# Products of the identity with itself at layer norm 3 taken out of a two-layer gated transformer kernel

## The diff under test

The two groups of products at layer norm 3 are left out, with the constant that gave their number. The nine at the start stay.

```diff
-WARM_UP, KEEP_WARM = 9, (6, 5)
+WARM_UP = 9
@@
                 for t in range(T):
-                    keep_warm(KEEP_WARM[t], Q_BANK)
                     ln_transpose(pe, 3, t)
```

## What the kernel has to compute

```python
x = x + tanh(g_xattn[0]) * L0_xattn(layernorm(x), ctx, ...)   # mixes columns by a 512x512 attention of ctx
x = x + tanh(g_ffn[0])   * L0_ffn(layernorm(x), ...)          # SwiGLU, inner size 2048
x = x + tanh(g_xattn[1]) * L1_xattn(layernorm(x), ctx, ...)   # 16 heads of 128, keys and values from ctx
x = x + tanh(g_ffn[1])   * L1_ffn(layernorm(x), ...)          # 8 experts, the best 2 by gate logits, and a shared one

# L1_ffn
logits = xf @ gate_w
top_logits, top_idx = top_k(logits, 2)
h = gelu(einsum('nd,edh->neh', xf, w1) + b1)
out_e = einsum('neh,ehd->ned', h, w2) + b2
out = gates @ out_e + gelu(xf @ shared_w1 + shared_b1) @ shared_w2 + shared_b2
```

## The kernel as it stood

| | before |
|---|---|
| time, median of 3 runs | 332.12 us (331.36 to 334.46) |
| profiled execution, its time | 331.33 us |
| its span, slowest core (core 7) | 329.6 us |
| spans of the 8 cores | 326.4 to 329.6 us |
| mean granted TensorE clock, core 7 / others | 0.994 / 0.999 to 1.000 |
| TensorE (PE) busy | 315.5 us, 96% |
| VectorE (DVE) busy | 229.3 us, 70% |
| ScalarE (ACT) busy | 216.9 us, 66% |
| GpSimd (POOL) busy | 156.3 us, 47% |
| chain that ended last | PE 70%, DVE 10%, POOL 9%, ACT 6% |

### One profiled run, no edit

One profiled execution on the slowest core, in us unless ns is written; L12 is line 12 of the kernel. 1 busy time (PEld: TensorE's weight loads), 2 busy tenths in 40 slices (PEclk: granted clock), 3 DMA queues, 4 the chain that ended last, 5 costly groups with the idle time before them and its releaser, 6 DMA issues.

```text
span 329.6 us, 5480 instructions; the slowest of 8 cores (326.4 to 329.6 us)
## 1 busy us (share of the span) xinstructions
PE 315.5 (96%) x2005; PEld 280.7 (85%) x2005; DVE 229.3 (70%) x404; ACT 216.9 (66%) x371; POOL 156.3 (47%) x131
## 2 busy tenths in 40 slices
PE   5999999999999999998899999999999989999996
PEld 4687899988988989787799999998887879999995
DVE  2397757855654654967788888898998545966754
ACT  3387595874874874658668787787776638756641
POOL 2235786198099298464433353543414442344410
PEclk9899999999999999999999999999999999999999
DMA  7612535535626627141320312214200504475601
GB/s 166 186 64 66 147 111 191 188 84 177 198 64 190 196 65 256 64 138 64 119 66 2 127 47 84 86 42 129 66 0 4 189 19 166 137 226 172 231 13 64
DMA packets 11312, 37.92 MB, mean 115 GB/s; under 512 B 1531, under 2 KB 1787, under 8 KB 11286
## 3 DMA queue, kind: packets, MB, share of 16 engines
q1 hardware_dynamic: 11286, 37.58, 36.1%
HBM read 37.05 MB, written 0.52 MB: 114 GB/s over the span
## 4 chain that ended last, share of the span: by engine, by line
PE 70%; DVE 10%; POOL 9%; ACT 6%; issue 2%; DMA 2%; SPq 0%
PE PS L138 18%; PE PS L139 18%; PE PS L140 18%; PE PS L368 5%; PE PS L1210 4%; POOL WORK L440 3%; POOL RK L437 3%; DVE XN L947 2%; PE PS L385 2%; PE PS L1129 2%; DMA RAW<-ctx_t 2%; POOL W_lo L286 1%; PE PS L1086 1%; DVE ST L307 1%; ACT W_hi L281 1%
## 5 line engine op out<-in xcount | busy, mean ns | idle before, releaser
L286 POOL TENSOR_TENSOR W_lo<-RAW,W_hi 128x1024 fp32r<-128x1024 f32 x38 | 92.7, 2442 | 76.4 <-ACT W_hi L281 75.8
L281 ACT ACTIVATE W_hi<-RAW 128x1024 fp32r<-128x1024 f32 x68 | 71.2, 1055 | 14.1 <-PE PS L140 7.3
L138 PE MATMUL PS<-XTh,W_hi 128*128 128x256 f32 x208 | 59.3, 285 | 0.1
L140 PE MATMUL PS<-XTh,W_lo 128*128 128x256 f32 x208 | 58.8, 283 | 0.0
L139 PE MATMUL PS<-XTl,W_hi 128*128 128x256 f32 x208 | 58.8, 283 | 0.0
L286 DVE TENSOR_TENSOR W_lo<-RAW,W_hi 128x1024 fp32r<-128x1024 f32 x30 | 40.3, 1350 | 14.5 <-ACT W_hi L281 14.1
L138 PEld LDWEIGHTS PS<-XTh,W_hi 128*128 128x128 f32 x208 | 39.8, 191 | 1.1 <-DVE XTl L353 0.5
L139 PEld LDWEIGHTS PS<-XTl,W_hi 128*128 128x128 f32 x208 | 39.9, 192 | 0.6
L140 PEld LDWEIGHTS PS<-XTh,W_lo 128*128 128x128 f32 x208 | 39.8, 192 | 0.0
L368 PE MATMUL PS<-W_hi,CTX_OR_PROBS 128*128 128x512 f32 x128 | 34.9, 396 | 0.0
L692 ACT ACTIVATE PS<-PS,NB,RQ 128x512 f32<-128x512 f32 x32 | 23.9, 748 | 10.2 <-DVE NB L936 10.2
(11 more groups left out here) (159 smaller groups left out, 768.5 us busy)
## 6 DMA issues: line engine op xcount, KB each, us to landing
RAW<-wb SPq DMA_DIRECT2D x24, 512.0 KB, 4.3
RAW<-wd SPq DMA_DIRECT2D x20, 512.0 KB, 4.0
RAW<-wc SPq DMA_DIRECT2D x16, 512.0 KB, 3.3
RAW<-wkv SPq DMA_DIRECT2D x8, 512.0 KB, 5.2
RAW<-ctx_t SPq DMA_DIRECT2D x2, 256.0 KB, 4.4
X<-x SPq DMA_DIRECT2D x2, 256.0 KB, 6.5
RAW<-wa SPq DMA_DIRECT2D x1, 256.0 KB, 3.0
out<-X SPq DMA_DIRECT2D x1, 256.0 KB, 2.1
```

Of the source, the lines that this page charges most:

```text
L138: nc.tensor.matmul(out, a_hi, b_hi, start=first, stop=False)
L140: return nc.tensor.matmul(out, a_lo, b_hi, start=False, stop=last)
L281: nc.scalar.activation(W_hi[:, i % RING, :], RAW[:, slot, :], ACT.Copy).then_inc(w_hi, 1)
L286: ops.tensor_tensor(W_lo[:, i % RING, :], RAW[:, raw_of(i)[0], :], f32(W_hi[:, i % RING, :]), ALU.subtract).then_inc(w_lo[LO_ON_VECTOR[i]], 1)
```

## A guess before measuring

At layer norm 3 a chain without the fillers was taken to set the end, with TensorE setting it from the second transposes on. 332.1 + 0.0 (removed work) + 1.7 (low clock) = 333.8 us, range 331.6 to 335.8 us.

## On the chip

The edit cost 0.94% of the run time.

| | before | after |
|---|---|---|
| time, median | 331.82 us (21 runs) | 337.33 us (21 runs) |
| ratio to the kernel before | | 1.0094, 95% interval 1.0051 to 1.0136 |
| profiled execution, its time | 331.33 us | 332.66 us |
| its span, slowest core | 329.6 us (core 7) | 330.9 us (core 4) |
| TensorE busy | 315.5 us | 314.5 us |

On 331.8 us the ratio is +3.1 us, with an interval of +1.7 to +4.5 us. The medians lie further apart than the ratio says, since they take in every execution and the ratio only those outside a slower state of the chip. In 16 of the 22 executions on record of the changed kernel some cores stand at a mean clock of 0.95 to 0.96 and take 334 to 338 us, next to cores of the same execution with 0.985 to 0.995 and mostly 327 to 332 us.

A forecast was written before the change was run, and what follows sets the result against it.

The forecast's parts named there:

- Nothing removed was on the path: Layer norm 3: the 2.78 us of TensorE filler work removed lies off the chain setting the end, saving 0.0 us directly.
- A pause of this length lets the clock fall: Layer norm 3: pauses growing to about 2.15 and 1.70 us may drop TensorE to 1.2 GHz, as after 2.13 us elsewhere.
- It may come in only some cores: Layer norm 3: the clock fall might hit only some cores, but the slowest of eight counts.
- The strongest rival: Layer norm 3: transposes in between and short pauses keep 2.4 GHz, time stays 332.1 us; no separate chance given.
- The term of 1.7 us: Second transposes, logit products and first expert products after layer norm 3 pay about 1.7 us if the clock falls.
- The price given for a stretch twice as long: After layer norm 3: a low clock lasting twice as long costs 3.4 us, giving 335.5 us, just over 1% slower.
- The sum of 1.7 us: Whole kernel: 0.0 us from removed work plus 1.7 us from the low clock, taking 332.1 to 333.8 us.

## Review

### Why the prediction was right, and where its steps missed

The prediction said 333.8 us, in a range of 331.6 to 335.8 us, 1.7 us more than before, by way of TensorE's clock. The kernel is slower: its ratio is 1.0094, interval 1.0051 to 1.0136, +3.1 us on 331.8 us, or 334.9 us. That lies in the range; the median of all its runs, 337.33 us, lies above it, and the ratio's interval reaches beyond the 1% up to which the prediction gave 0.79.

**The main cause** of the slowdown, as far as it is shown, is that TensorE's granted clock falls to 1.2 GHz at layer norm 3 on all eight cores, where it stayed at 2.4 GHz before, and that the gate logits' products and the first expert's products then run at half rate on the path that sets the end. From the second block's transposes to the transposes of the logits a core needs 6.76 to 7.71 us in place of 5.80 us. With the five products ahead of the second transposes put back and nothing else, the ratio was 0.9995 (0.9961 to 1.0029), and six of the eight cores of the profiled execution kept the full clock there; the other two had it back before or within the logit products, ahead of the first expert's. (Over the 12 executions of that kernel 46 of 96 cores kept a mean clock of 0.998 or more, against 0 of 368 without products.) With all eleven products put ahead of the first transposes, three of the eight cores fell and needed 7.14 to 7.18 us, and the five that did not fall needed 5.80 or 5.81 us. The size of this cause fits the +1.4 and +2.1 us of two repeats of the comparison, and the 1.2 us of those executions of the first one that hold no core at a mean clock of 0.96; what made the first one larger is open.

**"Nothing removed was on the path": right.** 2.78 us of TensorE work went, and the two blocks' transposes stayed 2.36 us apart on the slowest core, before and after.

**"A pause of this length lets the clock fall": right, by a precedent of one.** The only fall that the trace of before showed during the work came after 2.13 us without work near the start, in core 7; the other seven cores idled at most 1.40 us there, and none fell. At layer norm 3 the pauses became 1.99 and 1.71 us (2.15 and 1.70 us were foreseen), and all eight cores fell in each of three profiled executions. "It may come in only some cores" was too careful. The strongest rival, that the transposes between the pauses keep the clock up, did not hold in any of the 24 cores. The page "TensorE: Matmul & The Clock Gate" of the Trainium skill, section "What's actually happening", puts it as "the default state is throttled, and activity releases the throttle"; the trace agrees as to the release, since the clock is back at 1.00 within the products of the first expert (core 4: these start at 270.17 us, the clock is back at about 271.1 us).

**The term of 1.7 us: right in size, for reasons that partly cancel.** Measured were 0.96 to 1.91 us, 1.47 us in the mean over the eight cores. The prediction took one low stretch of 3.4 us, full of work. Where the stretch was 3.4 us long (core 4) it cost 0.96 us and not 1.7 us, since 1.2 us of it passed while ScalarE and VectorE split the second block (0.61 and 0.70 us on the chain). Where it was 6.8 us long (core 0) it cost 1.86 us. The price given for a stretch twice as long, 3.4 us, was wrong for the same reason: of the 6.8 us some 1.1 us lay in the pause, where a slow clock costs nothing, and 1.4 us behind ScalarE and VectorE; half of the 4.4 us that are left is 2.2 us, near to the 1.86 us.

**The sum of 1.7 us against a measured 3.1 us: short, and the rest is open.** With the same kernel compared again on two chips the ratio was 1.0041 and 1.0062, +1.4 and +2.1 us, which agrees with the price of the low stretch within their intervals (0.0 to 2.7 and 1.0 to 3.1 us). The larger figure of the first comparison comes with cores at a mean clock of 0.96 that take 334 to 338 us: half of the executions behind its ratio hold some, and the others are 1.2 us above the kernel before by their median. A mean of 0.96 over 335 us would be some 27 us at the low level, an estimate from (1 - 0.96) / 0.5 x 335, where the traced falls at layer norm 3 last 3.4 or 6.8 us, so most of it must lie elsewhere. These cores always come in pairs, 0 and 1, 2 and 3, 4 and 5, 6 and 7, which the falls at layer norm 3 do not. None of the traces holds such a core. The kernel before took over 335.5 us once in the 21 runs of that comparison, which speaks against the chip alone, and the changed kernel had no such core in the 24 executions of the two repeats, which speaks against the change alone. Their cause stays open.

### What to carry to other kernels

An engine's idle time that is off the critical path still costs nothing by itself, but TensorE's clock afterwards may: before products without a use are taken out of a pause, look at the granted clock before and behind it, and at what runs first behind it. Where few products are to do it, the last pause ahead of the work that sets the end is the place that paid here. Five products there, placed so that they end before the awaited operand is ready, gave a ratio of 0.9995, six in the earlier pause 1.0035, next to the 1.0041 of none. Eleven in the earlier pause gave 1.0015, so filling that one completely helped too; the intervals of these ratios are some 0.3% to either side and overlap. And price a low clock by the work that lies in it and not by its length.

### What the runs showed of the hardware

The clock need not fall in the pause that precedes the fall: with six products ahead of the first transposes and none ahead of the second, core 7 had an empty window from 262 to 263 us at 1.00, and windows at 1.00, 0.79 and 0.50 followed, with TensorE 0.97 us of the 1 us busy in the second of these. In core 5 the fall came about 2.2 us after the second transposes had begun. A busy share near 1 in the window of a fall is thus no evidence that the pause ahead of it has nothing to do with it.

The cores of one execution do not fall at the same point of the program. With no products at layer norm 3, six cores of the first profiled execution of that kernel were at the low level before their second transposes and cores 4 and 6 only after them, with pauses of the same length (core 4: 1.99 and 1.71 us, core 0: 1.99 and 1.70 us). So a kernel can have a part of its cores fall, 0, 2, 3, 7 and 8 of 8 in the traces of the five kernels here, and the slowest core decides.
